# Graph attention over 6144 nodes: x stored by tiles, six masks moved from the front into the first head

### Which function is being tuned?

```python
h = (x @ W.T + b).reshape(N, H, DH).transpose(1, 0, 2)
a = jnp.einsum('hnd,hdk->hnk', h, aw)
scores = leaky_relu(a[:, :, 0][:, :, None] + a[:, :, 1][:, None, :], 0.2)
mask = (adj > 0)[None, :, :]
p = softmax(where(mask, scores, NEG), axis=2)
p = where(mask, p, 0.0)
out = einsum('hij,hjd->hid', p, h)          # back to N x 512
return layernorm(x + out, axis=-1)
```

### What does the change do?

x is handed over so that each tile of x_t lies in one piece, 2 KB for each partition, where before it was four pieces of 512 B. The front makes the first 42 masks of chunk 0 (`FRONT_MASKS`); the last six are made in head 0, where chunk 1's first six were made. Chunk 1's masks are made in heads 1 to 7. SyncE loads the raw tiles of the six masks; in head 0 it stores the late maximum, loads two raw tiles, waits for that store, reads the maximum back and stores head 0's values, in this order, after the load of s for head 1. Raw slots go by tile number.

```diff
-MASKS_FIRST = (6,) * HEADS
+FRONT_MASKS = TILES - 6
+MASKS_FIRST = (0, 7, 7, 7, 7, 7, 7, 6)
@@ attend_block
-    x_tiles = t["x_t"].rearrange("(kb k) (t j) -> t k kb j", k=P, j=P)
+    x_tiles = t["x_t"]
@@ SyncE, load_raw: raw[:, k % RAW] becomes raw[:, j % RAW], and
+            def load_raw0(j):
+
+                sp.wait_ge(mask0_set, j - RAW + 1)
+                sp.dma_start(raw[:, j % RAW, :], adj_tiles[j, :, 0:CHUNK]).then_inc(raw0_loaded[j % RAW], 16)
@@ SyncE, frame
-                if after and not masks:
+                if after and not masks and c:
...
                 if splits:
 
-                    for k in range(RAW, 2 * RAW):
+                    if not follows:
+                        sp.wait_ge(late_maxed, 1)
+                        sp.dma_start(t["late"], part_late[:, :]).then_inc(late_stored, 16)
+                    for j in range(FRONT_MASKS + RAW, FRONT_MASKS + 2 * RAW if not follows else 0):
+                        load_raw0(j)
+                    for k in range(RAW, 2 * RAW if masks else 0):
                         load_raw(c, h, k)
+                    if not follows:
+                        sp.wait_ge(late_stored, 16)
+                        sp.dma_start(late_row[:, :], t["late"].rearrange("p one -> one p").broadcast_to([P, P])
+                                     ).then_inc(late_loaded, 16)
+                        store_values(0, 0)
                     if not follows:
                         for k in range(2):
                             sp.wait_ge(h_stored[k], 16 * (TILES // STORE_T // 2))
                         sp.wait_ge(h_late_stored, 16)
                     load_pieces(f, h, 2)
+                    for j in range(FRONT_MASKS + 2 * RAW, TILES if not follows else 0):
+                        load_raw0(j)
                     for k in range(2 * RAW, masks):
                         load_raw(c, h, k)
                     load_pieces(f, h, 3)
+                    if not follows:
+                        sp.wait_ge(mask0_set, TILES)
                     for k in range(RAW if after else 0):
                         load_raw(c, h + 1, k)
@@ SyncE, end of the front
-            sp.wait_ge(mask0_set, TILES)
-            for k in range(RAW):
-                load_raw(0, 0, k)
+            for j in range(FRONT_MASKS, FRONT_MASKS + RAW):
+                load_raw0(j)
...
-            store_values(0, 0)
             store_h(left.pop(0))
-            sp.wait_ge(late_maxed, 1)
-            sp.dma_start(t["late"], part_late[:, :]).then_inc(late_stored, 16)
-            sp.wait_ge(late_stored, 16)
-            sp.dma_start(late_row[:, :], t["late"].rearrange("p one -> one p").broadcast_to([P, P])).then_inc(late_loaded, 16)
@@ ScalarE, frame
-                    if not follows and a == masks_from:
+                    if not follows and masks_from <= a < masks_from + TILES - FRONT_MASKS:
+                        make_mask0(FRONT_MASKS + a - masks_from)
+                    if c == 0 and h == 1 and a == masks_from:
                         act.wait_ge(projected, STEPS)
-                    if c == 0 and h == 1 and a == masks_from:
                         act.wait_ge(late_maxed, 1)
@@ ScalarE, front
-            for i in range(TILES):
+            for i in range(FRONT_MASKS):
                 make_mask0(i)
-                if i + RAW < TILES:
+                if i + RAW < FRONT_MASKS:
@@ VectorE, make_word
+                if f == 0 and k >= FRONT_MASKS:
+                    dve.wait_ge(mask0_set, k + 1)
@@ VectorE, frame (first head)
+                    if not follows:
+                        dve.wait_ge(mask0_set, FRONT_MASKS)
@@ host
-    arrays = {"x": x, "x_t": np.ascontiguousarray(x.T), "adj_t": np.ascontiguousarray(adj.T),
+    arrays = {"x": x, "x_t": np.ascontiguousarray(x.reshape(TILES, P, KB, P).transpose(0, 3, 2, 1)),
+              "adj_t": np.ascontiguousarray(adj.T),
```

More of the change, by code:

```diff
@@ L374, in load_raw @@
                 sp.wait_ge(masks_made, c * TILES + j + 1)
-                sp.dma_start(raw[:, k % RAW, :],
+                sp.dma_start(raw[:, j % RAW, :],
                              adj_tiles[bass.ds(j, 1), :, bass.ds((c + 1) * CHUNK, CHUNK)]
-                             .rearrange("o j i -> (o j) i")).then_inc(raw_loaded[k % RAW], 16)
+                             .rearrange("o j i -> (o j) i")).then_inc(raw_loaded[j % RAW], 16)
+            def load_raw0(j):
+                sp.wait_ge(mask0_set, j - RAW + 1)
+                sp.dma_start(raw[:, j % RAW, :], adj_tiles[j, :, 0:CHUNK]).then_inc(raw0_loaded[j % RAW], 16)
             def frame(c, h, f, odd, h_odd, follows, last):
@@ L543, in make_mask @@
                 j = mask_tile(c, h, k)
-                act.wait_ge(raw_loaded[k % RAW], slot_count(c * TILES + j, k % RAW, RAW))
+                act.wait_ge(raw_loaded[j % RAW], slot_count(c * TILES + j, j % RAW, RAW))
                 act.sem_inc(act_waited, 1)
-                nc.scalar.activation(mask_of(1 - odd, j), raw[:, k % RAW, :], ACT.Sigmoid,
+                nc.scalar.activation(mask_of(1 - odd, j), raw[:, j % RAW, :], ACT.Sigmoid,
                                      bias=step[:, 0:1], scale=2 * HALF_STEP, saturate=False).then_inc(masks_made, 1)
```

### What does the profiler show before the change?

One profiled execution on the slowest core, in us unless ns is written; L12 is line 12 of the kernel. 1 busy time (PEld: TensorE's weight loads), 2 busy tenths in 40 slices (PEclk: granted clock), 3 DMA queues, 4 the chain that ended last, 5 costly groups with the idle time before them and its releaser, 6 DMA issues.

```text
span 2311.3 us, 87051 instructions
## 1 busy us (share of the span) xinstructions
PE 2272.9 (98%) x37357; PEld 2182.6 (94%) x37357; DVE 2202.0 (95%) x2110; ACT 1865.5 (81%) x1839; POOL 1631.2 (71%) x1001
## 2 busy tenths in 40 slices
PE   8998999999999999999999999999999999999997
PEld 3457999999999999999999999999999999999997
DVE  6778999999999999999999999999999999999998
ACT  3346899887899897899987899987899988777775
POOL 7556899986676766676766676767676767666664
PEclk9999999999999999999999999999999999999999
DMA  9985555452444441444441444442344432211110
GB/s 302 311 286 186 169 180 162 129 184 73 146 165 146 135 156 55 146 157 146 135 155 64 146 145 150 143 139 81 138 134 164 149 122 79 110 46 64 37 37 36
DMA packets 117632, 318.22 MB, mean 138 GB/s; under 512 B 9792, under 2 KB 51904, under 8 KB 111424
## 3 DMA queue, kind: packets, MB, share of 16 engines
q1 hardware_dynamic: 110656, 292.45, 38.3%
q10 hardware_dynamic: 6912, 25.17, 3.1%
HBM read 281.02 MB, written 36.57 MB: 137 GB/s over the span
## 4 chain that ended last, share of the span: by engine, by line
PE 80%; DVE 8%; DMA 6%; issue 3%; ACT 2%; POOL 1%; SPq 0%; DVEq 0%; ACTq 0%; POOLq 0%
PE acc L1196 40%; PE acc L1198 40%; DVE word L844 6%; DMA raw<-adj_t_dram 6%; ACT mask_bytes_even L524 1%; DVE moments L854 1%; POOL word L962 0%; DMA att_row<-att_dram 0%; ACT word L555 0%; ACT word L557 0%; ACT mask_bytes_odd L546 0%; DVE h L734 0%; DVE spread L859 0%; PE s_ps L1119 0%; ACT res L589 0%
## 5 line engine op out<-in xcount | busy, mean ns | idle before, releaser
L1196 PE MATMUL acc<-vals,word 128*128 x18432 | 2097.1, 220 | 10.8 <-POOL word L962 8.0
L1198 PE MATMUL acc<-vals,word 128*128 x18432 | 2097.0, 220 | 0.3 <-issue 0.3
L1196 PEld LDWEIGHTS acc<-vals,word 128*128 128x128 bf16 x18432 | 1801.3, 98 | 13.3 <-issue 13.2
L1198 PEld LDWEIGHTS acc<-vals,word 128*128 128x128 f16 x18432 | 1806.1, 98 | 0.2 <-issue 0.2
L844 DVE SCALAR_TENSOR_TENSOR word<-s_ps,r_word,mask_bytes_even 128x1024 f32<-128x1024 f32 x848 | 1020.4, 1276 | 26.4 <-PE acc L1198 25.1
L844 DVE SCALAR_TENSOR_TENSOR word<-s_ps,r_word,mask_bytes_odd 128x1024 f32<-128x1024 f32 x840 | 1011.7, 1277 | 21.0 <-PE acc L1198 19.0
L555 ACT ACTIVATE word<-s_sb,neg_r_word 128x1024 f32<-128x1024 f32 x576 | 659.8, 1146 | 196.9 <-PE acc L1198 195.5
L962 POOL TENSOR_TENSOR word<-word,mask_bytes_odd 128x1024 f32<-128x1024 f32 x288 | 581.3, 2020 | 294.9 <-ACT word L557 290.2
L962 POOL TENSOR_TENSOR word<-word,mask_bytes_even 128x1024 f32<-128x1024 f32 x288 | 581.3, 2021 | 233.1 <-ACT word L557 227.8
L557 ACT ACTIVATE word<-word,r_word 128x1024 f32<-128x1024 f32 x576 | 663.1, 1151 | 18.7
L546 ACT ACTIVATE mask_bytes_odd<-raw,step 128x1024 uint8<-128x1024 int32 (+1 forms) x144 | 163.4, 1135 | 18.0 <-DMA raw<-adj_t_dram 18.0
(11 more groups left out here) (102 smaller groups left out, 638.7 us busy)
## 6 DMA issues: line engine op xcount, KB each, us to landing
raw<-adj_t_dram SPq DMA_DIRECT2D x240, 512.0 KB, 3.8
vals<-values_dram SPq DMA_DIRECT2D x40, 1560.0 KB, 6.4
raw<-adj_t_dram ACTq DMA_DIRECT2D x48, 512.0 KB, 5.4
s_sb<-s_rows_dram SPq DMA_DIRECT2D x47, 512.0 KB, 3.6
x_t<-x_t_dram SPq DMA_DIRECT2D x60, 256.0 KB, 5.5
values_dram<-vals SPq DMA_DIRECT2D x8, 1560.0 KB, 6.1
res<-x_dram SPq DMA_DIRECT2D x6, 2048.0 KB, 9.4
h_piece<-h_dram SPq DMA_DIRECT2D x28, 384.0 KB, 3.4
```

The lines of the kernel that those rows point to most:

```text
L1196: nc.tensor.matmul(out, hi[:, i * P:(i + 1) * P], v, start=first and place == 0, stop=False, skip_group_check=True)
L1198: last = nc.tensor.matmul(out, lo[:, i * P:(i + 1) * P], v, start=False, stop=True, skip_group_check=True)
```

### What were the times without the change?

| what | before |
| --- | --- |
| median of 3 runs | 2314.29 us |
| the profiled execution's own time | 2313.12 us |
| its span in the trace | 2311.3 us |
| TensorE matmul busy | 2272.9 us (98%) |
| VectorE busy | 2202.0 us (95%) |
| ScalarE busy | 1865.5 us (81%) |
| GpSimd busy | 1631.2 us (71%) |
| mean DMA rate, 0 to 165 us | 307 GB/s |
| TensorE's first attention matmul | 189.49 us |

### What was predicted before the run?

Once the heads run, TensorE sets the pace, so gains lie in the front and in TensorE's waits: 6 us front plus 4.5 us first head minus 0.5 us for masks gives 10 us, 2304 us, range 2298.5 to 2309.5.

### What happened to the run time?

Faster: a run takes 0.5% less time than it did.

After the change the kernel takes 2303.75 us (median of five runs, 2301.86 to 2308.58); the kernel before, run five times beside it, takes 2316.16 us (2313.55 to 2318.09). The ratio is 0.995, with a 95% interval of 0.9938 to 0.9961. The profiled execution took 2303.75 us, its span is 2301.9 us against 2311.3 before. The profiled execution of the kernel before (2313.12 us) was faster than each of its five timed ones, so the two traces show 9.4 of the 12.4 us between the medians; where the other 3 us lie, the traces do not show.

What follows compares the result with a forecast made beforehand.

Steps and rivals of the forecast that it cites:

- 6 us from the front: Before TensorE's first attention matmul: exponentials start 4.5 us earlier and TensorE waits 1 to 2 us less for x.
- The masks hold up the exponentials: End of the front, ScalarE: 42 masks instead of 48 end some 20 us earlier, so exponentials start 4.5 us earlier.
- TensorE's start follows the chain: End of the front: TensorE's waits behind the exponentials shrink and its start moves with them; front together about 6 us.
- x by tiles helps: Front: 2 KB packets for x and 3 MB less adjacency spare TensorE 1 to 2 us of waiting for x.
- The wait of 5.0 us in the first head comes from SyncE's stop on the late maximum, and 4.5 us of it come back: First head: raw tiles are fetched before SyncE's 9.06 us wait, giving back about 4.5 us of TensorE's wait for GpSimd.
- the way to a slower kernel: Late last two raw tiles stop ScalarE 10 us in head 0; about 2322 us; slower by over 0.2%: 0.04.
- The waits of the second head, 3.0 us, stay: Second head: the 3.0 us left of TensorE's waits for GpSimd belong there and stay, so no gain.
- Seven masks a head cost 0.5 us: Heads: seven masks instead of six add about 1.1 us of ScalarE to a 44 us head; 0.5 us allowed.

### Why the prediction of 2304 us was right, and two of its terms were not

The prediction: 6 us from the front, 4.5 us from a wait in the first head, 0.5 us back for seven masks a head, 10 us in all. Measured were 2303.75 us, 12.4 us less than the kernel before beside it, and 9.4 us less span in the profiled executions. That the time itself was met so closely is in part luck: the sum was taken from 2314.3 us, and the kernel before took 2316.2 in the comparison. The main cause of the gain is the front: TensorE's first attention matmul starts at 183.02 us instead of 189.49, because ScalarE, freed of six of its 48 masks, is free to make the exponential as soon as its argument comes. No kernel moved the masks alone; that they carry the gain is read from differences. Handing x over by tiles alone brought nothing that can be measured, changing SyncE's order alone 2.2 us, and with either of them put back 10.4 and 9.8 us of the gain stayed.

Step by step.

- **The masks hold up the exponentials.** Right, and more so than was said. The first exponential moved from 164.97 to 156.31 us, 8.66 us. Of these, 4.0 us are the argument's (156.19 instead of 160.15) and 4.7 the waiting for the masks. With masks and order changed but x left as it was, the exponential followed the argument at once, at 160.24, and the kernel took 2307.27 us against 2317.62.
- **TensorE's start follows the chain.** The sum, about 6 us, was met (6.47), by two misses that cancel. x was put at 1 to 2 us, and the argument came 4.0 us earlier. And only 6.47 of the exponential's 8.66 us reached TensorE, since from the exponential to its start it is 26.7 us instead of 24.5. Of these 2.2 us, 1.3 are VectorE's bounds and a tile of h, which had lain in its wait of 3.32 us and came to lie in the chain; the other 0.9 us are spread over the steps behind them.
- **x by tiles helps.** Only together with the masks. Alone it left the time where it was (ratio 1.0001, 0.9991 to 1.001), since the DMA rate did not rise (305 GB/s with packets of 512 B, 307 with 2 KB) and the front still ended with the masks. How much it is worth beside them is open: 3.7 us in the traces, 2 to 3 in the medians, nothing in the ratios (0.995 with and without it), and one execution with x as before, SyncE's order alone changed, wrote the argument at 156.99 too.
- **The wait of 5.0 us in the first head comes from SyncE's stop on the late maximum, and 4.5 us of it come back.** This step failed in its size. The wait fell to 3.3 us and head 0 by 1.46 us (50.43 to 48.97; 50.28 in another execution). The stop was moved, not removed: SyncE now waits 9.85 us for the same landing ahead of the last two raw tiles, and the store of 1.56 MB of values stands in front of them, so the first of them takes 9.50 us to land. The prediction had named this path, as the way to a slower kernel, and gave it nothing in the sum. With that store put behind the two loads, the waits in head 0 fell to 1.08 and 0.82 us and head 0 to 45.05 us.
- **What a wait costs.** The prediction counted the wait alone. Behind the waits of 5.0 us and of 3.3 us TensorE runs on at a granted clock of 0.50, from 215.3 to about 220.4 us and from 214.3 to about 220.2, 21 matmuls in 2 us instead of 39, which costs about 2.5 and 3 us more (half of the stretch). With SyncE's order alone changed in the kernel before, waits of 5.6 us in pieces of at most 3.0 had no such stretch, and head 0 was 1.8 us shorter.
- **The waits of the second head, 3.0 us, stay.** This step failed too. They fell to 1.8 us, and head 1 from 47.40 to 45.63 us. The length of head 1 follows the landing of one raw tile, which SyncE fetches 5.7 us into the head: 9.79 us before, 8.03 after. Head 1 less that landing is 37.6 us in seven of the eight traces (47.40 with 9.79, 47.16 with 9.56, 45.63 with 8.03, 45.30 with 7.67); in the eighth, x handed over as before, the granted clock fell in head 1, which took 48.06 us with 8.82. What makes the tile land sooner was not tested. Where it took 8.03 and 7.67 us, SyncE had issued the store of the values ahead of it 2.6 us before head 0's sums were taken; where it took 9.5 to 9.8 us, under 1 us before. So the heads trade with each other: with the values stored behind the last two raw tiles, head 0 took 45.05 us and head 1 was back at 47.16.
- **Seven masks a head cost 0.5 us.** No cost shows: heads from the third on take 43.6 us before and after.

So the front gave 6.5 us, head 0 1.5 and head 1 1.8, where the forecast had 6, 4.5 and 0. The over-priced wait and the gain in head 1 that was not foreseen made the sum come out.

### What carries over to other kernels?

When two engines' chains meet at a barrier, see which of the two arrives last before speeding either: here x by tiles gained nothing until ScalarE's chain was shortened, and after that VectorE's own work, hidden in the old wait, took back 1.3 us of 8.7. When a wait of an in-order queue is moved behind some loads, look at what stands behind it now, and at the bytes of the transfer in front of them; and price a long wait of TensorE with the stretch at half clock that can follow it. When a head gets shorter or longer without a change to it, look in the chain for the one transfer that it stands behind.

### What did the runs show of the hardware?

- Fourfold packets for over a quarter of the bytes left the rate as it was: 305 and 307 GB/s in the first 140 us. One queue moved 0.81 MB more, the other 0.56 MB less.
- The granted clock fell to 0.50 behind single waits of TensorE of 5.0, 3.3 and 5.7 us, but also, in the kernel with x handed over as before, behind 2.65 us with two shorter waits ahead of it and behind 2.23 us in the next head; with SyncE's order alone changed it did not fall behind 3.0 us. So the length of the last wait alone doesn't decide it. The Trainium skill, in TensorE: Matmul & The Clock Gate, section What's actually happening, has the clock at one of two levels, 1.2 and 2.4 GHz; the rows agree, with 0.50 and 1.00 and values between them only in windows in which it changes.
- The store of the late maximum, 512 bytes, took 9.85 us to land while 768 KB of h and the load of s (512 KB) went ahead of it and 1 MB of raw tiles was issued behind it. In the kernel before, SyncE stood 9.06 us for it with the h alone ahead of it, and in that time, from 198 to 202 us, the DMA engines moved nothing (0 GB/s). So the bytes around it do not account for the whole time; what does stays open.
